# Graph network kernel: the count stage reads its places four at a time, and two support sums move behind it

**Profiler page.** The page is one execution under the profiler, slowest core; times in us unless marked ns, Lnnn a source line. Parts: engine busy times, 40 slices in busy tenths (PEclk is TensorE's granted clock), DMA queues, the critical chain, the costliest instruction groups (busy, mean ns, idle before and its releaser), DMA issues.

```text
span 1157.8 us, 18292 instructions
## 1 busy us (share of the span) xinstructions
PE 1032.8 (89%) x5067; PEld 785.5 (68%) x5068; DVE 768.0 (66%) x1408; ACT 602.8 (52%) x931; POOL 364.5 (31%) x375
## 2 busy tenths in 40 slices
PE   6575994799999999997999999599899999996997
PEld 2233772577777777775855555378699999996786
DVE  5684952699898988986534454653376666666665
ACT  2345530799898889885111222262355555554330
POOL 1332103577777777773220100200030000003060
PEclk9676897899999999998899999899999999998899
DMA  7002416888888888883620000236522222202101
GB/s 254 1 1 83 183 74 224 255 259 261 259 261 261 257 262 262 259 263 113 269 91 1 1 1 0 73 127 201 145 56 55 56 56 56 55 1 107 40 19 55
DMA packets 62582, 152.18 MB, mean 131 GB/s; under 512 B 8240, under 2 KB 25392, under 8 KB 62256
## 3 DMA queue, kind: packets, MB, share of 16 engines
q1 hardware_dynamic: 41392, 82.08, 22.0%
q0 software_dynamic: 21120, 69.22, 19.1%
HBM read 130.30 MB, written 20.97 MB: 131 GB/s over the span
## 4 chain that ended last, share of the span: by engine, by line
PE 62%; POOL 15%; DVE 9%; issue 8%; ACT 2%; DMA 2%; SPq 1%; DVEq 0%; ACTq 0%
POOL arena L512 15%; PE ps L1031 9%; PE ps L963 7%; PE ps L324 5%; PE ps L326 5%; PE ps L325 5%; PE ps L1010 5%; PE ps L1019 5%; PE ps L884 4%; PE ps L785 3%; PE ps L957 3%; PE ps L899 3%; DVE arena L1225 3%; DMA arena<-in_attr_t_dram 1%; PE ps L1083 1%
## 5 line engine op out<-in xcount | busy, mean ns | idle before, releaser
L512 POOL DMA_INDIRECT arena<-messages_dram,src_i x264 | 253.6, 961 | 147.6 <-issue 137.3
L1351 DVE SCALAR_TENSOR_TENSOR msg_lo<-ps,msg_hi 128x1024 fp32r<-128x1024 f32 x132 | 161.5, 1224 | 9.2 <-ACT msg_hi L670 2.8
L661 ACT ACTIVATE ps<-arena 128x1024 f32<-128x1024 f32 x132 | 135.7, 1028 | 29.2 <-DMA arena<-messages_dram,src_i 17.0
L670 ACT ACTIVATE msg_hi<-ps 128x1024 fp32r<-128x1024 f32 x132 | 133.8, 1013 | 2.5 <-PE ps L884 2.4
L884 PE MATMUL ps<-w1e_hi,attr_hi 128*128 128x512 f32 x264 | 108.7, 412 | 29.0 <-ACT ps L661 27.5
L1453 DVE CUSTOM_DVE_ANT_0 arena<-ps,arena 128x1024 f32<-128x1024 f32 x64 | 78.3, 1225 | 82.8 <-PE ps L1010 82.6
L1031 PE MATMUL ps<-arena 128*128 128x64 f32 x1024 | 121.3, 272 | 0.0
L730 ACT ACTIVATE arena<-arena,low 128x1024 f32<-128x1024 f32 x64 | 73.4, 1149 | 91.3 <-DVE low L1453 91.3
L1031 PEld LDWEIGHTS ps<-arena 128*128 128x128 f32 x1024 | 119.3, 192 | 0.0
L899 PE MATMUL ps<-msg_hi,oh_edge 128*128 128x512 f32 x264 | 104.7, 397 | 2.9 <-DVE msg_lo L1351 2.4
L884 PE MATMUL ps<-w1e_hi,attr_lo 128*128 128x512 f32 x264 | 103.9, 394 | 0.0
(11 more groups left out here) (280 smaller groups left out, 1941.4 us busy)
## 6 DMA issues: line engine op xcount, KB each, us to landing
arena<-in_attr_t_dram SPq DMA_DIRECT2D x132, 128.0 KB, 4.0
queries_keys_dram<-stage SPq DMA_DIRECT2D x16, 512.0 KB, 2.8
k_h<-queries_keys_dram SPq DMA_DIRECT2D x16, 512.0 KB, 6.9
arena<-messages_dram,src_i POOLq DMA_INDIRECT x264, 4.1
counts_dram<-arena SPq DMA_DIRECT2D x1, 4096.0 KB, 13.1
turned_counts_dram<-arena SPq DMA_DIRECT2D x8, 512.0 KB, 2.6
arena<-counts_dram SPq DMA_DIRECT2D x1, 4096.0 KB, 15.6
q_h<-queries_keys_dram SPq DMA_DIRECT2D x16, 256.0 KB, 5.1
```

The source lines that it names most:

```text
L512: pool.indirect_dma_start(out=gath[:, u, j * D:(j + 1) * D], out_offset=None, in_=p_dram, in_offset=bass.IndirectOffsetOnAxis(ap=src_i[:, ...
L661: act.activation(pair(u), gath[:, u % SLOTS, :], ACT.Copy).then_inc(seeded, 1)
L670: act.activation(msg_hi[:, u % PAIRS, :], pair(u), ACT.Relu).then_inc(hi_set, 1)
L1351: dve.scalar_tensor_tensor(msg_lo[:, u % PAIRS, :], pair(u), 0.0, msg_hi[:, u % PAIRS, :].bitcast(F32), ALU.max, ALU.subtract).then_inc(lo ...
```

**Old kernel.**

| what | value |
|---|---|
| median of 3 runs | 1162.23 us |
| the profiled execution, its span | 1159.86 us, 1157.8 us |
| mean granted clock of TensorE | 0.94 |
| window 30.6 to 60.0 us: TensorE busy, VectorE busy, granted clock | 18.61 us, 21.18 us, 0.66 |
| window 60.0 to 88.0 us: the same | 19.57 us, 22.12 us, 0.74 |
| window 88.0 to 108.8 us: the same | 13.83 us, 9.28 us, 0.66 |
| window 108.8 to 117.9 us: the same | 4.01 us, 3.61 us, 0.50 |
| window 117.9 to 130.0 us: the same | 11.07 us, 11.84 us, 0.85 |
| VectorE's comparison of a group (88 of them) | 671 ns mean |

**Task.**

```python
edge_index = jnp.stack([src, dst])
# first layer
support = x @ weight                                   # 1024x512 by 512x512
adj = zeros((n, n)).at[edge_index[0], edge_index[1]].set(1.0) + eye(n)
degree = adj.sum(axis=1, keepdims=True)
d_inv_sqrt = where(degree > 0, rsqrt(degree), 0.0)
out = (d_inv_sqrt * adj * d_inv_sqrt.T) @ support + bias
x = _layernorm(x + out)
# ... a message layer, an attention layer and a mean layer over the same edges
```

**Change tried.** TensorE's stream loads the places of four groups ahead of the first of the four, instead of one place a group. SyncE reads the needs of groups 0 and 1 first, and then eight at a time. Inside the count stage the fifth and sixth support sums stand at groups 24 and 48; the seventh follows the last group, and the eighth the first turned block of counts. VectorE copies these two out later, and ScalarE, VectorE and GpSimd wait for them. Three semaphores of the planning become one (`plan_mm`), which changes no order.

```diff
-    CRING, ORING, FIRST, EVERY = 4, 8, 4, 16
+    CRING, ORING, FIRST, EVERY, AMONG = 4, 8, 4, 24, 6
...
-    GATES = 8
+    GATES, PLACES = 8, 4
...
@@ sync
-                for g in range(0, GROUPS, GATES):
-                    needs = [sp.value_load(ready_i[0:1, n:n + 1], min_val=1, max_val=BANKS) for n in range(g, g + GATES)]
+                for g in (0, *range(2, GROUPS, GATES)):
+                    needs = [sp.value_load(ready_i[0:1, n:n + 1], min_val=1, max_val=BANKS)
+                             for n in range(g, min(g + GATES if g else 2, GROUPS))]
                     for ready in needs:
                         sp.wait_ge(count_free, ready)
                         sp.sem_inc(bank_ready, 1)
@@ gpsimd
             pool.wait_ge(s_w1h, 16)
+            pool.wait_ge(sup_mm, NB)
             split(w1h_s, w1h_hi, w1h_lo, after=sup_split)
@@ scalar
             for b in range(NB):
+                if b >= AMONG:
+                    act.wait_ge(sup_late, b - FIRST + 1)
                 act.activation(sup_hi[:, b, :], sup[:, b, :], ACT.Copy, scale=dinv[:, b:b + 1]).then_inc(sup_scaled, 1)
@@ tensor
-                ahead = place_of(0)
                 for g in range(GROUPS):
-                    if isinstance(r, int) and g and g % EVERY == 0 and FIRST + g // EVERY - 1 < NB:
+                    if isinstance(r, int) and g and g % EVERY == 0 and FIRST + g // EVERY - 1 < AMONG:
                         supports(FIRST + g // EVERY - 1)
-                    place = ahead
-                    if g + 1 < GROUPS:
-                        ahead = place_of(g + 1)
+                    if g % PLACES == 0:
+                        ahead = [place_of(n) for n in range(g, g + PLACES)]
+                    place = ahead[g % PLACES]
                     pe.wait_ge(bank_ready, r * GROUPS + (g + 1))
                     pe.wait_ge(hot_set, r * GROUPS + (g + 1))
...
             rounds(pe, count_round, 0, PASSES)
+            supports(AMONG)
...
             turn_counts(0)
+            supports(AMONG + 1)
@@ vector
-                    if isinstance(r, int) and g > EVERY and g % EVERY == 9:
+                    if isinstance(r, int) and g > EVERY and g % EVERY == 9 and FIRST + g // EVERY - 1 < AMONG:
                         i = FIRST + g // EVERY - 1
                         dve.wait_ge(sup_mm, i + 1)
-                        dve.tensor_copy(sup[:, i, :], ps[:, 4 + i % 4, :])
+                        dve.tensor_copy(sup[:, i, :], ps[:, 4 + i % 4, :]).then_inc(sup_late, 1)
...
+            dve.wait_ge(sup_mm, AMONG + 1)
+            dve.tensor_copy(sup[:, AMONG, :], ps[:, 4 + AMONG % 4, :]).then_inc(sup_late, 1)
             dve.wait_ge(root_set, 2)
             dve.reciprocal(dinv[:], root[:]).then_inc(dinv_set, 1)
             counts_turned(0)
+            dve.wait_ge(sup_mm, AMONG + 2)
+            dve.tensor_copy(sup[:, AMONG + 1, :], ps[:, 5 + AMONG % 4, :]).then_inc(sup_late, 1)
+            dve.wait_ge(sup_late, NB - FIRST)
             dve.wait_ge(dinv_set, 1)
             for b in range(NB):
                 dve.wait_ge(sup_scaled, b + 1)
```

More of the change, by code:

```diff
@@ L274, in gnn_kernel @@
         s_ct = [sem(f"turned_counts_stored_{u}") for u in range(4)]
-        base_set, base_mm, hits_set, hits_sum, ends_set, ends_mm = (sem(n) for n in
-            ("base_set", "base_mm", "hits_set", "hits_sum", "ends_set", "ends_mm"))
+        base_set, hits_set, ends_set, plan_mm, sup_late = (sem(n) for n in ("base_set", "hits_set", "ends_set", "plan_mm", "sup_late"))
         plan_set = sem("plan_set")
@@ L772, in _ @@
             pe.wait_ge(base_set, 1)
-            pe.matmul(ps[:, 7, 0:TILES], ones[0:1, :], dst_f[0:1, :], start=True, stop=True).then_inc(base_mm, 1)
+            pe.matmul(ps[:, 7, 0:TILES], ones[0:1, :], dst_f[0:1, :], start=True, stop=True).then_inc(plan_mm, 1)
             pe.wait_ge(const_set, 6)
@@ L789, in _ @@
             pe.wait_ge(hits_set, 6)
-            pe.matmul(ps[:, 7, 500:506], ones[:], hits[:], start=True, stop=True).then_inc(hits_sum, 1)
+            pe.matmul(ps[:, 7, 500:506], ones[:], hits[:], start=True, stop=True).then_inc(plan_mm, 1)
             pe.wait_ge(s_w0, 16)
@@ L795, in _ @@
             pe.wait_ge(ends_set, 1)
-            pe.transpose(ps[0:1, 7, 0:P], end_f[:, 0:1], ident[:]).then_inc(ends_mm, 1)
-            pe.wait_ge(ends_mm, 1)
+            pe.transpose(ps[0:1, 7, 0:P], end_f[:, 0:1], ident[:]).then_inc(plan_mm, 1)
+            pe.wait_ge(plan_mm, 3)
             pe.wait_ge(ends_set, 2)
@@ L1122, in _ @@
             dve.tensor_copy(t1, i1)
-            dve.wait_ge(base_mm, 1)
+            dve.wait_ge(plan_mm, 1)
             dve.tensor_copy(base_f[:], ps[:, 7, 0:TILES])
@@ L1153, in _ @@
             dve.tensor_scalar(end_p[:], part_f[:], 3.0, 3.0, ALU.mult, ALU.add)
-            dve.wait_ge(hits_sum, 1)
+            dve.wait_ge(plan_mm, 2)
             link(dve.tensor_reduce(hit_f[:], ps[:, 7, 500:506], mybir.AxisListType.X, ALU.add))
@@ L1195, in _ @@
             dve.sem_inc(ends_set, 1)
-            dve.wait_ge(ends_mm, 1)
+            dve.wait_ge(plan_mm, 3)
             link(dve.tensor_copy(end_i[0:1, :], ps[0:1, 7, 0:BANKS]))
```

**After the run.** The kernel needs nearly the same time, 0.33% more.

The changed kernel takes 1165.8 us (median of 6 runs, 1164.45 to 1167.82) against 1161.99 us of the kernel before (6 runs, 1159.97 to 1164.41): a ratio of 1.0033, 95% interval 1.0018 to 1.0047. It is slower by 3.8 us. The span of the profiled execution went from 1157.8 to 1163.4 us; the one before is of an execution of 1159.86 us, 2.1 us under its median, the one after of 1165.23 us, 0.6 us under, so the two traces lie 5.4 us apart where the medians lie 3.8 us apart.

The account below looks back on a forecast made before the run. The prediction took TensorE's own sequencer, not its array, to pace the count stage at about 0.86 us a group. It summed -1.2 + 2.7 = +1.5 us and predicted 1163.5 us, range 1151 to 1167.

Parts of the forecast that it names:

- a much faster count stage: Count stage: if four loads overlap, it falls to VectorE's pace, 59 us, and the kernel ends near 1149 us; faster 0.30.
- same: Whole kernel: the outcome of no difference in time, given 0.47, beside faster 0.30 and slower 0.23.
- Four loads in a row cost four single loads: TensorE's count stage: place loads do not overlap, so 88 groups keep about 0.86 us each.
- The earlier first gate is taken back: Start of the count stage: group 2 waits for SyncE's next eight loads, which end near 31.6 us.
- Two sums fewer inside the stage save 1.2 us: Count stage: four sums, mostly covered by sequencing, cost at most 2.4 us, so removing two saves about 1.2 us.
- The gap behind the last count costs 2.7 us: After the last count: first turn about 1.6 us late; with second sum and copy, splitting moves by about 2.7 us.

**Why the prediction was right in its direction and short in its size.**

The main cause of the 3.8 us: two support sums were put on the path between the last count and the first aggregation product. With that move alone the kernel took 1167.76 us against 1162.12 us (+5.6 us); with the loads by four and the short first gate but all late sums back in the stage it took 1160.12 us (-2.0 us); the two add to +3.6 us. The prediction was +1.5 us (put at 1163.5 us, where 1162.23 + 1.5 is 1163.7; range 1151 to 1167). The direction came out, and 1165.8 us lies within the range, near its upper end; the range reaches far down because it made room for a much faster count stage. The likeliest outcome named was "same" (0.47); 0.33% is little, but its interval, 0.18% to 0.47%, is clear of zero.

Point by point:

- *Four loads in a row cost four single loads.* Right. In the changed kernel they start 0.63 us apart and the groups keep 0.89 us. TensorE's sequencer still paces the stage, so the chance given to a stage at VectorE's pace found no support.
- *The earlier first gate is taken back.* SyncE now reads two needs ahead of the first gate instead of eight, and the forecast was that the third group would wait for the next eight. Right in the trace: the first two groups run at 28.41 us, the next two wait until 31.29 us for SyncE's next eight loads.
- *Two sums fewer inside the stage save 1.2 us.* Too much when the move is alone: from the last early sum to the last count 84.20 us against 84.33 us. Together with the loads by four the stretch is 82.83 us, 1.5 us shorter; with the loads and the gate but without the move it is 83.76 us, 0.6 us shorter. Why the two together give more than their sum was not tried.
- *The gap behind the last count costs 2.7 us.* This is the step that failed: it measured 6.5 us (VectorE's first eviction comes 25.5 us after the last count, before 19.06 us). The forecast let the first of the two late sums run inside the idle time of TensorE ahead of the first turn of a block of counts, so that of its 4.9 us only 1.6 us would show. That overlap did not happen. TensorE's sequencer stands 3.35 us (before) and 3.41 us (after) at the branch that skips the further count rounds, and the sum was written behind that branch. So it starts 2.74 us after the last count, and the first turn starts 8.25 us after the last count instead of 2.98 us. With the sum written ahead of the branch the turn started after 5.6 us, and the kernel took 1162.49 us. The missed overlap is thus worth 2.64 us (8.25 - 5.61) of the 6.5 us.
- *What was not in the sum at all.* The eight remainders on VectorE take 6.43 us instead of 5.38 us, because GpSimd's casts, which now wait for the last sum, run beside them; with the casts held back they took 5.4 us again. That is 1.05 us more.
- *What is left is near the forecast.* With the sum ahead of the branch the first turn ends 1.73 us later than before (6.65 us after the last count against 4.92 us), and the second sum with its copy adds 1.06 us between the first turn and the splitting into remainders (4.20 us against 3.14 us). 1.73 + 1.06 + 2.64 + 1.05 = 6.5 us. That the first two come to 2.8 us, close to the 2.7 us, is in part luck. The first late sum took 5.6 to 5.7 us and not 4.9 us, beginning at a granted clock of 0.50, and the idle time was 2.98 us and not 3.2 us (108.7 us is the start of the last product, not its end); the turn, at a granted clock of 1.00, took 1.04 us instead of 1.94 us and gave this back. And the 2.7 us do not follow from the prediction's own figures: with 4.9 us for the second sum as well, its steps give 4.1 us; 2.7 us needs about 3.5 us, which is what that sum measured at the upper clock.

Up to the first eviction the traces show +6.5 - 1.5 = +5.0 us for the whole change, and the medians +3.8 us. The traced execution before was 2.1 us faster than its median and the one after 0.6 us, which would account for the difference if those 2.1 us lie ahead of the first eviction; no trace shows where they lie.

What stays open: the 2.0 us that the loads by four and the short gate give are larger than the 0.5 us by which the first eviction comes earlier in the trace of the kernel that has these two alone (102.92 us after the start of the last early sum, before 103.39 us). The fast traced execution before may be the reason here too; the interval reaches down to 0.8 us (0.07%), and the 2.0 us were not split between the two parts.

**What to carry to other kernels.**

Idle time of an engine is only free for work that its sequencer can reach: look at what the sequencer does in the gap (branches, register loads), and put filling work ahead of a branch in the stream, not behind it. A gap also has a length: two sums of 5.7 and 3.5 us do not fit into one of 3 us, and inside a stage that waits for its sequencer they were almost free (taking them out alone shortened it by 0.1 us). Reading registers in batches did not quicken the stage (0.89 us a group after, 0.86 us before), because every load was still followed by the operations on its own answer.

**What the runs showed of the hardware.**

- A branch over further rounds held TensorE's sequencer 3.35 to 3.85 us, at both places where it stands, in all six kernels of this case, and the same instruction took 0.05 to 0.07 us on SyncE, VectorE, ScalarE and GpSimd. It does not wait for the array: with a sum queued ahead it ran from 107.3 to 110.8 us while the array worked until 113.8 us. The Trainium skill, "Runtime: NRT & Kernel Launch", section "Instruction fetch mechanics", says that a taken branch to a place outside the engine's window of instructions has to fetch it first. The trace agrees as far as it shows one packet of an instruction queue (0.02 MB) between 105.5 and 110.0 us, around the branch of the changed kernel; that this is the cause, and why TensorE alone is held, was not tried.
- VectorE's operation with two tensors in SBUF took 0.87 us in the mean of eight (up to 1.10 us) when GpSimd's casts ran beside the first of them, and 0.75 us without them, and the casts took 0.84 and 0.63 us. The Trainium skill, "GPSIMD Engine Reference", section "Key points", says that GpSimd shares its SBUF interfaces with VectorE and contends with operations that have two SBUF inputs; the trace agrees with these numbers.
